# Four graph layers on one core: block offsets read once for eight cell groups, folded message weights, relation table by node, first norm in thirds

### What does this kernel compute?

```python
def _L0_gnn_ref(H, row, col, num_nodes):      # cosine attention
    Hn = H / jnp.maximum(norm, EPS)
    scores = jnp.sum(Hn[row] * Hn[col], axis=1)
    ...
    out = jax.ops.segment_sum(attn[:, None] * H[col], row, num_segments=num_nodes)
def _L1_gnn_ref(...):                         # message network and gated update
    h = jax.nn.relu(x @ W1.T + b1)
    messages = h @ W2.T + b2
    agg = jax.ops.segment_sum(messages, dst, num_segments=node_features.shape[0])
    gi = agg @ w_ih.T + b_ih
    gh = node_features @ w_hh.T + b_hh
    ...
def _L2_gnn_ref(X, W, A, src, dst, etype):    # one matrix per relation
    XW = jnp.einsum('nf,rfo->rno', X, W)
    msg = XW[etype, src] * A[:, None]
    Y = jax.ops.segment_sum(msg, dst, num_segments=X.shape[0])
...
x = _layernorm(x + _L0_gnn_ref(x, src, dst, 3125), axis=-1)
x = _layernorm(x + _L1_gnn_ref(...), axis=-1)
x = _layernorm(x + _L2_gnn_ref(x, L2_gnn_W, edge_weight, src, dst, edge_type_8), axis=-1)
x = _layernorm(x + _L3_gnn_ref(...), axis=-1)   # two attention convolutions
```

### What was edited?

The cell round grows from seven groups to eight, with the ranking still in seven parts; the number of groups stays 378. SyncE reads the 32 block offsets of a round in one go, in bytes, and issues all four block transfers of a group; ScalarE issues none. One strided copy packs the five edge scalars in place of five copies. The second message matrix is multiplied into the gate weights at the start, and the projection of the sums falls away. The relation table is laid out by node, with the eight relations of a node side by side. The first norm goes over the nodes in three parts, and TensorE may begin after each. The clears of the gather tile move to GpSimd, that of the ones row to the start. The group tables are worked out with the groups over the partitions and spread by a matmul, ahead of the first pass.

```diff
-CELL_ROUND = 7
+RANK_PARTS = 7
+CELL_ROUND = 8
 CELL_UNROLL = 2 * CELL_ROUND
-NC = NBLK // NSC * CELL_ROUND
-CODE = 8
+NC = NBLK // NSC * RANK_PARTS
...
-            def load_expo(g, slot):
-                v = nc.values_load_multi_w_load_instructions(
-                    code[0:1, ds(g.k * CODE + G, G - 1)], engines=[mybir.EngineType.SP], min_val=0, max_val=(NT * NT - 1) * P * P,
-                    skip_runtime_bounds_check_because="the codes are clamped to the last block when they are written")[1]
+            def load_expo(g, slot, at_blocks):
                 wait_done(sp, Cells.weights, g, back=EXPO_RING)
                 sp.nop(nofuse=True)
-                for j in range(G - 1):
-                    sp.dma_start(expo[:, slot, tile(j)], expo_all[ds(v[j], P * P)].rearrange("(p c) -> p c", c=P))\
+                for j in range(G):
+                    sp.dma_start(expo_bytes[:, slot, j * 4 * P:(j + 1) * 4 * P], expo_all_bytes[ds(at_blocks[j], P * P * 4)].rearrange("(p c) -> p c", c=4 * P))\
                         .then_inc(s_expo[slot], 16)
-            def cell_round(r, attr, last):
-
-                for c in range(CELL_ROUND):
-                    load_expo(Group(r * CELL_ROUND + c, c, 0), c)
+            def cell_round(r, attr, last, groups=CELL_ROUND):
+
+                at_blocks = nc.values_load_multi_w_load_instructions(
+                    code_blocks[0:1, ds(r * (CELL_ROUND * G), groups * G)], engines=[mybir.EngineType.SP], min_val=0,
+                    max_val=(NT * NT - 1) * P * P * 4,
+                    skip_runtime_bounds_check_because="the codes are clamped to the last block when they are written")[1]
+                for c in range(groups):
+                    load_expo(Group(r * CELL_ROUND + c, c, 0), c, at_blocks[c * G:(c + 1) * G])
...
-                for m, src_ in ((M_SRC, key_f[0]), (M_REL, rel_f), (M_LO, lo_f[1]), (M_W, w_in), (M_A, a_in)):
-                    A(rw[:, :, FW + m:FW + m + 1], src_[:, c].unsqueeze(2), ACT.Copy)
+                A(rw[:, :, FW:RF], edge_scalars[:, c, :], ACT.Copy)
...
-            def last_block(g):
-                slot, _ = expo_slot(g)
-                at_block = act.value_load(code[0:1, ds(g.k * CODE + 2 * G - 1, 1)], min_val=0, max_val=(NT * NT - 1) * P * P)
-                wait_done(act, Cells.weights, g, back=EXPO_RING)
-                act.nop(nofuse=True)
-                act.dma_start(expo[:, slot, tile(G - 1)], expo_all[ds(at_block, P * P)].rearrange("(p c) -> p c", c=P))\
-                    .then_inc(s_expo[slot], 16)
...
-            transposes(lambda t: OUT[:, t * NV:t * NV + D + 1], D + 1, *s_aT)
-            pe.wait_ge(s_aT[1], 5)
-            project(w2b_t[:, :], qT, D + 1, D, *s_mT)
-            pe.wait_ge(s_mT[1], 5)
+            transposes(lambda t: OUT[:, t * NV:(t + 1) * NV], NV, *s_aT)
...
-                    mm(o[:, 0:3 * D], mT[:, tile(5 * b + j)], wi_t[:, :], start=True, stop=False, skip_group_check=True)
+                    mm(o[:, 0:3 * D], qT[:, tile(5 * b + j)], wg_t[:, :], start=True, stop=False, skip_group_check=True)
...
-            xwv = t_rel.rearrange("(r t p) f -> t p r f", r=RELS, p=P)
+            xwv = t_rel.rearrange("(t p r) f -> t p (r f)", r=RELS, p=P)
...
-            V.memset(xg[:, :, :, :], 0.0)
-            link(V.memset(xT[D:D + 1, :], 1.0))
-            V.memset(xg[:, :, :, XW_ - 1:XW_], 1.0)
-            link(V.tensor_tensor(Wk[:, :, :], outv[:, :, 0:D], per_node(stat[:, 1, :]), ALU.mult))
-            link(V.tensor_tensor(Wk[:, :, :], Wk[:, :, :], X[:, :, :], ALU.add))
-            layer_norm()
+            for t in THIRDS:
+                link(V.tensor_tensor(Wk[:, t, :], outv[:, t, 0:D], per_node(stat[:, 1, t]), ALU.mult))
+                link(V.tensor_tensor(Wk[:, t, :], Wk[:, t, :], X[:, t, :], ALU.add))
+                layer_norm(t)
+            nodes_done()
...
             clear(q1, False)
+            V.memset(outv[:, :, D + 1:NV], 1.0)
+            group_tables()
             split_nodes(Bt, D, s_A[1], 5)
```

More of the change, by code:

```diff
@@ L45 @@
 RANK_STEPS = 8
+THIRDS = [slice(0, 10), slice(10, 20), slice(20, NT)]
 NB = NT + 1
@@ L53 @@
 RF = FW + 5
-M_SRC, M_REL, M_LO, M_W, M_A = range(5)
+M_SRC, M_LO, M_REL, M_W, M_A = range(5)
 SCRATCH_KIND = "Internal"
@@ L92 @@
 assert TAIL <= NC * G <= KEYS - -(-(EP * EC - EDGES) // P) and NODES < SIDE * P and EC % HOT == 0
-assert (EDGES + NT * NT * (P - 1)) // P + NT * (G - 1) <= NC * G and NC % CELL_UNROLL == 0
+assert (EDGES + NT * NT * (P - 1)) // P + NT * (G - 1) <= NC * G
 assert NSLOT // P % FILL == 0 and NT * SIDE <= SIDE * SIDE and CENTRE * BUCKET == 1 << 24
@@ L137, in gnn_kernel @@
         wh_t = sb("wh_t", [D + 1, 3 * D])
+        wg_t = sb("wg_t", [NV, 3 * D])
         rel_t = sb("rel_t", [D, RELS * D])
@@ L152, in gnn_kernel @@
         qT = qT_all[0:NV, :]
-        mT = sb("mT", [D + 1, NPAD])
+        tables = sb("tables", [P, NPAD])
         OUT = sb("OUT", [P, NT * NV])
@@ L171, in gnn_kernel @@
         key_i = [part_of(sort_a, 4 + i).bitcast(i32) for i in range(2)]
-        key_f = [part_of(sort_b, i) for i in range(2)]
-        lo_f = [part_of(sort_b, 2 + i) for i in range(2)]
+        key_f = [part_of(sort_b, 2 - 2 * i) for i in range(2)]
+        lo_f = [part_of(sort_b, 1 + 2 * i) for i in range(2)]
+        edge_scalars = sort_b[0:EP, 2 * EC:7 * EC].rearrange("p (m c) -> p c m", m=RF - FW)
         rel_f, w_in, a_in = (part_of(sort_b, 4 + i) for i in range(3))
@@ L204, in gnn_kernel @@
         cell_i = lo_s[:, 0:NT * NT].bitcast(i32)
-        sum_at = mT[0:1, 0:NC].bitcast(i32)
-        block_of_s = mT[0:1, NC:2 * NC]
-        block_of_d = mT[0:1, 2 * NC:2 * NC + NC * G].rearrange("p (g j) -> p g j", j=G)
+        sum_at = tables[0:1, 0:NC].bitcast(i32)
+        block_of_s = tables[0:1, NC:2 * NC]
+        block_of_d = tables[0:1, 2 * NC:2 * NC + NC * G].rearrange("p (g j) -> p g j", j=G)
         x_rows = qT_all[:, :].rearrange("p (t f) -> p t f", f=P)
-        code = xT[0:1, 0:NC * CODE].bitcast(i32)
+        code_nodes = xT[0:1, 0:NC * G].bitcast(i32)
+        code_blocks = xT[0:1, NC * G:2 * NC * G].bitcast(i32)
         pair_hm = Wk[:, :, :].rearrange("p t f -> p (t f)").bitcast(bf16).rearrange("p (t f) -> p t f", f=P)
@@ L225, in gnn_kernel @@
         group_lo = lo_d[:, 0:NG * G]
-        bucket_f, base_f = (lo_d[:, a:a + NG] for a in (1000, 1240))
+        GC = -(-NG // P)
+        group_cmp, group_num, group_at = (lo_d[:, a:a + n] for a, n in ((0, GC * (NT - 1)), (64, GC), (72, 2 * GC)))
+        group_diag = lo_d[:, 128:128 + 2 * GC * P]
         group_src = big[:, 2048:2048 + NG * G].bitcast(i32)
@@ L447, in cell_sweep @@
                 peeled(t, True)
-            loop(rounds // 2 + 1, NC // U - 1, False)
+            assert rounds % 2 == 0 and rounds // 2 + 1 == NC // U - 1
             for t in range((NC // U - 1) * U, NC + 3):
@@ L510, in done @@
             e.wait_ge(s.sem, s.base + s.n * s.per)
-        wqT = rows[0:D, :, :].rearrange("p t f -> p (t f)")[:, 0:2 * (D + 1)].rearrange("p (i f) -> p i f", i=2)
-        WEIGHTS = [(w1s_t, w1s), (w1d_t, w1d), *((w1e_t[i * FE:(i + 1) * FE, :], w1e) for i in range(3)), (w2b_t, w2b), (wi_t, wi), (wh_t, wh), (rel_t, xw_w)]
+        wqT = rows[0:D, :, :].rearrange("p t f -> p (t f)")[:, 0:3 * (D + 1)].rearrange("p (i f) -> p i f", i=3)
+        WEIGHTS = [(w1s_t, w1s), (w1d_t, w1d), *((w1e_t[i * FE:(i + 1) * FE, :], w1e) for i in range(3)), (w2b_t, w2b), (wi_t, wi), (wh_t, wh), (wg_t[D + 1:NV, :], wi[D:D + 1, :]), (rel_t, xw_w)]
         for i in range(2):
@@ L555, in _ @@
                 scatter(q)
+            pool.wait_ge(Cells.sum.sem, NC)
+            pool.memset(xg[:, :, :, :], 0.0).then_inc(s_fillt, 1)
+            pool.wait_ge(s_fillt, 3)
+            pool.memset(xg[:, :, :, XW_ - 1:XW_], 1.0).then_inc(s_fillt, 1)
+            pool.wait_ge(s_fillt, 4)
             cols = slice(VAL, VAL + D)
             for i, (q, table) in enumerate(zip(passes[1:], (t_a, t_rel, t_x3, t_h)), 1):
-                pool.wait_ge(q.start, 16 * (NT if i == 2 else 1))
+                pool.wait_ge(q.start, 16 * (2, NT, 1, 1)[i - 1])
                 def gather(g):
@@ L613, in store_chunk @@
                              stage[:, n % STAGE, :].rearrange("p (s c) -> p s c", c=P)).then_inc(s_stored[n % STAGE], 16)
+            expo_all = t_edge0.rearrange("a b -> (a b)")[0:NPAD * NPAD]
+            expo_all_bytes = expo_all.bitcast(mybir.dt.uint8)
+            expo_bytes = big[:, 0:EXPO_RING * S].bitcast(mybir.dt.uint8).rearrange("p (n s) -> p n s", n=EXPO_RING)
             expo_blocks = expo_all.rearrange("(d s p c) -> d p s c", s=NT, p=P, c=P)
@@ L657, in _ @@
                 cell_round(q, False, False)
+            cell_round(NC // CELL_ROUND, False, False, NC % CELL_ROUND)
             for j in range(NSC):
@@ L675, in load_rows_or_table @@
                 if g.static and g.k == SLOTS4 - 1:
-                    sp.wait_ge(s_A[1], 5)
```

(124 more changed lines are left out.)

42 lines of the change are left out of this document (13 added, 29 removed).

### What did one profiled run look like?

The page is one execution under the profiler, slowest core; times in us unless marked ns, Lnnn a source line. Parts: engine busy times, 40 slices in busy tenths (PEclk is TensorE's granted clock), DMA queues, the critical chain, the costliest instruction groups (busy, mean ns, idle before and its releaser), DMA issues.

```text
span 6377.2 us, 158278 instructions
## 1 busy us (share of the span) xinstructions
PE 4414.6 (69%) x34842; PEld 3739.2 (59%) x34843; DVE 4216.8 (66%) x13054; ACT 2650.6 (42%) x9049; POOL 4162.4 (65%) x4298
## 2 busy tenths in 40 slices
PE   2444777778766666674333333888888878888887
PEld 2223677777765555563333333777777767777776
DVE  7998566665566666655444444777777757777776
ACT  1323677777533333332111111444444434444443
POOL 0543677773077777745777776777777747777774
PEclk7776555555555555555555555555555555555555
DMA  3443444444222222222111112111111121111113
GB/s 124 115 118 89 106 115 115 115 114 110 77 42 41 41 41 40 41 23 59 26 26 26 26 26 27 25 26 26 26 26 26 26 22 26 26 26 26 26 26 22
DMA packets 618400, 329.69 MB, mean 52 GB/s; under 512 B 247911, under 2 KB 555167, under 8 KB 618202
## 3 DMA queue, kind: packets, MB, share of 16 engines
q0 software_dynamic: 137024, 129.39, 11.9%
q1 hardware_dynamic: 426746, 173.51, 10.5%
q10 hardware_dynamic: 54432, 24.80, 1.5%
HBM read 245.12 MB, written 82.18 MB: 51 GB/s over the span
## 4 chain that ended last, share of the span: by engine, by line
POOL 25%; issue 24%; PE 16%; SPq 12%; DVE 12%; DMA 9%; ACT 1%; DVEq 1%; ACTq 0%; POOLq 0%
POOL xg L566 25%; SPq L642 7%; DMA xg<-conv_nodes,gidx 6%; PE PS L768 5%; SPq L636 4%; PE PS L759 2%; DVE qT_all L1497 2%; DVE qT_all L1498 2%; PE PS L979 1%; PE PS L749 1%; PE PS L791 1%; DMA xg<-relation_nodes,gidx 1%; PE PS L777 1%; DMA big<-edges_by_source 1%; DVE big L1462 1%
## 5 line engine op out<-in xcount | busy, mean ns | idle before, releaser
L566 POOL DMA_INDIRECT xg<-conv_nodes,gidx x1808 | 1711.4, 947 | 649.9 <-issue 463.6
L549 POOL DMA_INDIRECT edges_by_destination<-row,slot_i x810 | 853.2, 1053 | 657.1 <-ACT slot_i L1046 430.2
L566 POOL DMA_INDIRECT xg<-source_part,gidx x832 | 806.5, 969 | 484.1 <-issue 252.0
L566 POOL DMA_INDIRECT xg<-relation_nodes,gidx x832 | 785.3, 944 | 365.2 <-issue 245.6
L768 PE MATMUL PS<-xg,sort_b 128*128 128x66 f32 x3616 | 879.2, 425 | 3.5 <-DVE sort_b L1888 3.5
L876 PE MATMUL PS<-qT_all,xg 128*128 x3024 | 739.4, 426 | 180.6 <-DVE xg L1713 169.1
L1806 DVE TENSOR_TENSOR OUT<-OUT,PS 128x65 f32 (+1 forms) x1664 | 370.1, 222 | 746.8 <-PE PS L979 530.9
L979 PE MATMUL PS<-xg,sort_b 128*128 128x64 f32 x1664 | 408.4, 427 | 644.2 <-DMA xg<-relation_nodes,gidx 403.4
L768 PEld LDWEIGHTS PS<-xg,sort_b 128*128 128x128 f32 x3616 | 812.5, 330 | 43.5 <-issue 31.1
L876 PEld LDWEIGHTS PS<-qT_all,xg 128*128 128x128 f32 x3024 | 678.1, 329 | 245.9 <-issue 242.3
L979 PEld LDWEIGHTS PS<-xg,sort_b 128*128 128x128 f32 x1664 | 370.3, 327 | 683.6 <-issue 642.8
(11 more groups left out here) (343 smaller groups left out, 8875.0 us busy)
## 6 DMA issues: line engine op xcount, KB each, us to landing
big<-edges_by_source SPq DMA_DIRECT2D x1134, 64.0 KB
edges_by_source<-sort_a SPq DMA_DIRECT2D x125, 320.0 KB, 2.8
xg<-conv_nodes,gidx POOLq DMA_INDIRECT x1808
big<-edges_by_source ACTq DMA_DIRECT2D x378, 64.0 KB
edges_by_destination<-feat SPq DMA_DIRECT2D x1, 15688.0 KB, 44.6
rows<-edges_by_destination SPq DMA_DIRECT2D x208, 74.0 KB
xg<-source_part,gidx POOLq DMA_INDIRECT x832
xg<-relation_nodes,gidx POOLq DMA_INDIRECT x832
```

The lines of the kernel that those rows point to most:

```text
L549: pool.indirect_dma_start(out=t_edge1[:, :], in_=row1[:, j, c * RF:(c + 1) * RF], in_offset=None, out_offset=bass.IndirectOffsetOnAxis(ap= ...
L566: pool.indirect_dma_start(out=xg[:, g.ring, j, cols], out_offset=None, in_=table[:, :], in_offset=bass.IndirectOffsetOnAxis(ap=gidx[:, g.r ...
```

### What were the times without the change?

| | |
|---|---|
| median of 3 runs | 6381.34 us |
| profiled execution, its own time | 6379.06 us |
| span of the profile | 6377.2 us |
| busy: TensorE, VectorE, GpSimd, ScalarE | 69%, 66%, 65%, 42% |
| granted TensorE clock, mean of the span | 0.532 |
| chain that ended last | GpSimd 25%, issue 24%, TensorE 16%, SyncE's queue 12%, VectorE 12%, DMA 9% |
| cell groups | about 600 to 1706 us |
| first pass, second pass | end near 2821 us, near 3965 us |

### Did it help?

Change in run time: -0.22%.

The kernel after takes 6364.51 us (median of 12 runs, 6354.54 to 6384.52), the one before 6379.82 us (12 runs, 6371.97 to 6388.54): ratio 0.9978, 95% interval 0.9969 to 0.9987, about 14 us less. The profiled execution after has a span of 6362.6 us.

The account below looks back on a forecast made before the run. SyncE was taken to pace the cells before; after, TensorE the groups alone and GpSimd's scatters the packing rounds. Cells 120, norm 12, projection 8 and relation stores 5 us: 6381 - 145 = 6236 us, range 6180 to 6305.

Parts of the forecast that it names:

- The step that failed: Cells beside packing: a round of eight groups takes 20.5 us, from GpSimd's 15 scatters (19 to 20 us) and TensorE's 18.7.
- the cells' forecast gain: Cells: 42 rounds stay near 865 us, 42 groups at 2.4 us replace 84 at 2.56; about 120 us less.
- The groups without packing: Cells without packing: SyncE needs about 1.9 to 2.2 us a group, so groups go to TensorE's pace, about 2.4 us.
- The first norm: Between the stages: clears before the norm leave and the thirds let TensorE begin early, 12 us less.
- The projection and the relation table: Between the stages: message projection and its copies go, 8 us; relation rows by node shorten the stores, 5 us.
- The four gather passes: Gather passes: all four were to keep their pace.
- The way to slower: Cells: byte-typed transfers cost SyncE 0.7 us each, groups 3.0 us, 3.4 beside packing; kernel near 6510 us; slower had chance 0.04.
- the 25 us of the other stages: Outside the cells: gains of 12 us (first norm), 8 us (projection and copies) and 5 us (relation stores).

### Why was the prediction wrong?

The forecast was 6236 us (6180 to 6305), 145 us less; the kernel took 6364.51 us, 14 us less (ratio 0.9978, 0.9969 to 0.9987). The direction was right, the size ten times too large.

**The main cause: SyncE's instruction queue paces the cells after, and it had as much to do for a group as before.** The change takes register reads off it and puts the fourth block transfer of each group on it. For eight groups without packing SyncE needed 8 x 2.46 = 19.7 us before and needs 15.8 + 2.6 = 18.4 us after, only 1.3 us less, and its three attribute loads cost another 4.7 us a round in the kernel after. With nothing changed but the fourth transfer given back to ScalarE the kernel took 6252.35 us. With the attribute loads given to ScalarE, and issued earlier, it took 6196.46 us, and TensorE, not SyncE, then set the pace of the cells. Part of the saving was undone where the packing runs: before, the wait behind an attribute load passed mostly beside the next register read (0.4 us lost a load), and with that read gone 1.05 us a load are lost. The parts put into the kernel before one at a time gave 9 us less for the cells and 23 us less for everything else. That SyncE paced the kernel before as well is read from its chain of waits, in which SyncE's queue has most of the time beside the packing; no run took work off SyncE in that kernel.

**The step that failed: a packing round of eight groups was put at 20.5 us, as if GpSimd's scatters bounded it; it took 23.4 us.** (In a round, 15 columns of edges are packed and scattered beside eight cell groups, and SyncE loads their attributes in three transfers.) The prediction had worked out SyncE's need for groups alone and then left SyncE out of the bound for the rounds, though its attribute loads stand in the same queue. 42 rounds x 2.9 us = 122 us, which is the whole of the cells' forecast gain. The 20.5 us were a fair bound for the other engines: with the attribute loads moved to ScalarE, a round took 20.0 us; with the fourth transfer back on ScalarE it was 20.9 us, with SyncE still alone in the chain. Beside packing a group therefore went from 2.96 to 2.93 us and no further, and the 42 groups that moved into the packing's rounds made each round longer, 20.7 to 23.4 us: 42 x 2.7 = 113 us for groups that had cost 42 x 2.56 = 108 us on their own.

**The groups without packing came out as forecast.** The prediction put SyncE's need at 1.9 to 2.2 us a group and the pace at about 2.4 us in place of 2.56. SyncE's need is 1.98 us for the issues and 2.6/8 = 0.3 us for the read, 2.3 us, slightly more; the pace is 2.29 us, with TensorE busy 66.4 of 70 us. One address instruction per issue did go, but the issue itself then took 0.38 us in place of 0.33: from one issue to the next it was 0.50 us before and is 0.475 us after.

**The attribute loads' cost was not in the sum.** Each costs SyncE about 1.6 us, because the issue behind it is held up. It is the shape, not the bytes: with each load of 127 rows cut into 112 and 15 the hold-up went (0.36 us in place of 1.0 to 1.4), and the kernel took 6310.69 us. The Trainium skill, page DMA: Bandwidth & Descriptors, section Why a DMA increments its semaphore by 16 and not by 1, says that a transfer issued by SyncE runs on the largest number of DMA engines up to 16 that divides its rows, so 127 rows go over one. By that rule the cut restores the spread, and the run agrees (54 us); which engines worked on the load no row here shows.

**The first norm was to give 12 us and gave nothing that shows at the end of the message tables.** They end at 1749.7 us in place of 1752.1 us, but the cells had ended 2.1 us earlier: from the last sum of the cells it is 45.9 us in place of 46.2. Four terms cancel:

- The norm begins 2.2 us behind that sum in place of 6.6, as the clears are gone from VectorE. It could have been less: a step on 25 columns took VectorE 1.53 us in place of 0.18 us, and it ended within 0.1 us of GpSimd's clear of 1.83 us that ran beside it.
- The norm in thirds takes VectorE 18.1 us in place of 14.0 us.
- TensorE could begin early only with its transposes: behind the norm stand 2.1 us in place of 6.3 us before the products of the message tables start.
- These products take 21.5 us in place of 19.2 us, and the matmul that spreads the group tables adds 2.0 us. In the kernel before, TensorE had been idle for 20.8 us ahead of its transposes, and over the 26 us that hold most of the products the granted clock was 0.57, a part of them at the higher level (2.4 GHz). In the kernel after, with TensorE idle for at most 9.3 us at a time, it was 0.50, the lower level (1.2 GHz) throughout. All six kernels with the norm in thirds show 0.50 there, the two with the norm in one piece 0.57.

GpSimd's first pass, whose gathers begin 6.2 us earlier and then wait once for 3.7 us, ends 1 us later than before.

**The projection and the relation table came out near the forecast.** 7.0 us measured for 8 expected, and the relation gathers begin 14.2 us earlier, of which 8.5 us belong to the table for 5 expected: a store's issue fell from 0.83 to 0.32 us and its landing from 4.2 to 2.0 us. The four gather passes kept their pace, a median of 0.944 us an operation.

**The way to slower did not come.** It was to come from byte-typed transfers at 0.7 us an issue; they issue in 0.38 us. Its price was added up wrongly as well: 336 groups at 3.4 us and 42 at 3.0 us in place of 42 rounds of 20.7 us and 84 groups at 2.56 us are 184 us more, with the 25 us of the other stages near 6540 us and not 6510.

### What carries over to other kernels?

When work moves from one engine's queue to another, add up the whole queue of the receiver in every stretch where it works, side jobs included, before taking the next engine's bound as the new pace. Where an instruction that issues a transfer lasts longer than its neighbours, as 1.0 to 1.4 us against 0.38 us here, look at the shape of the transfer ahead of it and try another row count. An instruction taken out of a queue gives nothing back where a wait passed beside it. Measure a register read by its number of words before batching reads: eight reads of four words cost 2.4 us here, one of 32 words 2.05 us.

### What did the hardware show unexpectedly?

- A register read of SyncE took 0.30 us for four neighbouring words, 0.67 us for three neighbouring words, with eight words from one read to the next, and 2.05 us for 32. What makes the three slow was not tried.
- A transfer of 127 rows of 640 B held up the next issue in the same queue by about 1 us, and a one-row load right behind it by 2.6 us (2859 against 252 ns). Two transfers of 112 and 15 rows held up neither.
- Issues of transfers with 128 rows followed each other at 0.49 to 0.51 us with two address instructions between them and at 0.43 to 0.48 us with one; with one, the issue itself mostly lasted 0.38 us in place of 0.33.
- A step of VectorE on 25 columns took 1.53 us in the six kernels in which GpSimd cleared a tile beside it, and 0.18 us in the two in which it did not. That the clear slowed it is not shown by an edit of its own.
- The hundred products of the message tables took 21.5 us at a granted clock of 0.50 and 19.2 us at 0.57; TensorE had been idle for at most 9.3 us at a time ahead of the first and for 20.8 us ahead of the second.
